# The last softplus third by pairs, the first segment's transfers in two parts, and step inputs made inside the scan

## The chip, the cores and the metric

The kernel runs on one core of a Trainium2 chip. The metric is the device time of one launch in microseconds (us). Times inside the program are counted from the span's start, the first instruction that the profiler recorded. The engines are TensorE (matmuls, PE in the rows), VectorE (DVE), ScalarE (ACT), GpSimd (POOL) and SyncE (SP, which issues the transfers here). Each runs its own list of instructions in order, and they meet only at semaphores.

## The reference

A token embedding (four batch rows of 1101 tokens, 64 features) goes through a gated linear recurrence, a mixture of experts, a selective state space layer and a routed feed-forward layer. The change lies in the third of these:

```
xz = x @ W_in.T;  xc, z = split(xz)
u  = silu(conv(xc) + conv_b)
dt_lo, Bm, Cm = split(u @ W_xproj.T)
dt = softplus(dt_lo @ W_dt.T + b_dt)
for t in steps:
    h = h * exp(dt[t] * A) + (dt[t] * u[t]) * Bm[t]
    y[t] = sum(h * Cm[t])
out = (y + u * D) * silu(z) @ W_out.T
```

The channels are 128, the states 32 for each channel, the steps 1104 with padding.

## The kernel before

Tokens are cut into thirds of 368 columns (`G`), batch rows into two pairs (`NPAIR`). The stage before the scan has six units, u = 0 to 5: unit u is pair u % 2 of third u // 2, so it is 736 columns wide on 128 partitions. A third of both pairs is 1472 wide.

For each unit TensorE makes the convolution (`conv_in`), the gate (`gate_in`), the 16 low-rank step rows (`low_rank`), B (`b_in`), the steps (`dt_in`) and C (`c_in`). B and C share two banks of PSUM: `c_in(u)` waits until B was copied out (`b_ev`), `b_in(u + 1)` until C was (`c_ev`). Low-rank rows and steps share two others. ScalarE applies silu to convolution and gate (`conv_out`, `gate_out`), copies the low-rank rows (`left`) and writes |x + b| of the steps (`magnitude`). VectorE copies B (`b_out`, L1858) and C (`c_out`, L1875), and writes max(x + b, 0) less a constant (`dt_out`, L1868).

The softplus follows once per third: exponential and logarithm on ScalarE (`logarithms`), which need a table load there and another one back to silu; a clamp (`small_part`, L1883) and a maximum with an addition (`large_part`, L1889) on VectorE; a square on ScalarE (`square`); and on VectorE `steps_out`: the series (L1895), the sum, which is the step dt (L1898), and the product dt * u, the step input (L1900, counted by `dt_ready`). For the last third all of this runs after unit 5. Then VectorE zeroes one column of four PSUM banks (L1920), which TensorE waits for before the first spread of steps.

The scan has 12 segments: segment s is batch row s % 4 of third s // 4. A segment has 16 steps (192 in all, t), each of 8 channels. The rows dt and dt * u of a segment are held as three bf16 parts, so that a matmul with a 0/1 matrix can spread a channel's row to its 32 states without loss. The first part is read from the upper halves of the f32 words; the other two are rests that GpSimd computes (`split_first`, L1526, and `split_second`, L1532). SyncE then issues 24 transfers for each segment (L445), 3 parts x 2 arrays x 4 channel blocks, which stack the parts on 96 partitions.

In each step TensorE spreads the input (L798) and the step (L810), ScalarE takes the exponential (decay), VectorE multiplies by B (`input_term`, L1926) and runs two scans (L1944), GpSimd multiplies by C (`output_term`, L1505), and TensorE sums over the states (L828). In every fourth step (t % 4 = 3) the input product is GpSimd's (L1513): ScalarE moves the spread out of PSUM for it (`move_input`, into one array, so the next move waits for the product before). Rings of four buffers hold inputs, states and outputs of the scan.

What sets the order is the code itself: each engine's list stands as written, with these waits.

## Time and profile before

| | |
|---|---|
| time, median of 3 runs | 960.23 us (959.74 to 961.48) |
| profiled execution, its time | 961.51 us |
| its span, first to last instruction | 959.6 us |
| busy over the span | TensorE 765.7, VectorE 762.6, GpSimd 555.0, ScalarE 493.7 us |
| the stage of the six units | about 343 to 411 us |
| the scan | about 411 to 861 us |

A row of the timeline gives the start of an instruction, its length, engine, line, operation, output and inputs with partitions x elements, how many like it stand in a row, and in brackets how long the engine was idle before it and what ended that. The rows name memory by the allocation: `pair_arrays`, `big`, `spread_rows` and `token_weights` are parts of SBUF, `PS` is PSUM. A granted clock of 1.00 is 2.4 GHz, 0.50 is 1.2 GHz.

### The profile page before, as it was taken

The numbers are of one execution on the slowest core, as the hardware profiler recorded it, in microseconds if no ns is written. First come the engines' busy times: TensorE is split into PE (matmuls) and PEld (weight loads), VectorE is DVE, ScalarE is ACT, GpSimd is POOL, SyncE is SP. The second block draws the span as 40 slices with busy tenths as digits, with TensorE's granted clock in tenths as the row PEclk, the third lists the DMA queues.
The fourth block names the chain that finished last, engine by engine and source line by source line (L and its number), as shares of the span: only waits on it lengthen the run. The fifth ranks groups of instructions, "written<-read, shape, count | busy, mean of one in ns | idle before, by whom it ended". The sixth has DMA issues, their size and how long they took to land.

```text
span 959.6 us, 11632 instructions
## 1 busy us (share of the span) xinstructions
PE 765.7 (80%) x3741; PEld 291.7 (30%) x3741; DVE 762.6 (79%) x1116; ACT 493.7 (51%) x1071; POOL 555.0 (58%) x374
## 2 busy tenths in 40 slices
PE   6887366569899989578877888887888888888795
PEld 4443133247544334211211121111211111114463
DVE  1336999989644336799999999999999999994476
ACT  1247330226556566655555566565655555553652
POOL 0021198746610000178999989999999999881200
PEclk9999586659999999866577666667667667659898
DMA  9210000000000000110101101101001011000001
GB/s 385 93 66 1 1 0 0 0 1 3 1 1 1 2 1 1 46 31 18 49 15 34 44 7 46 32 17 49 25 24 48 17 32 48 1 0 1 0 1 48
DMA packets 19931, 28.47 MB, mean 30 GB/s; under 512 B 9759, under 2 KB 18975, under 8 KB 19103
## 3 DMA queue, kind: packets, MB, share of 16 engines
q1 hardware_dynamic: 19871, 27.73, 9.6%
q8 instruction: 30, 0.49, 0.2%
q14 instruction: 30, 0.25, 0.1%
HBM read 13.02 MB, written 1.13 MB: 15 GB/s over the span
## 4 chain that ended last, share of the span: by engine, by line
PE 45%; DVE 31%; issue 13%; ACT 8%; SPq 1%; POOL 1%; DMA 1%; DVEq 0%; ACTq 0%; POOLq 0%
DVE pair_arrays L1944 12%; PE PS L828 7%; PE PS L798 6%; DVE pair_arrays L1926 5%; PE PS L639 5%; PE PS L473 4%; PE PS L810 3%; DVE pair_arrays L1674 3%; ACT token_weights L988 3%; DVE big L1688 2%; PE PS L930 2%; ACT pair_arrays L988 2%; ACT PS L988 2%; PE PS L576 1%; SPq L445 1%
## 5 line engine op out<-in xcount | busy, mean ns | idle before, releaser
L1944 DVE TENSOR_TENSOR_SCAN pair_arrays<-PS,pair_arrays 128x369 f32<-128x369 f32 (+1 forms) x384 | 332.0, 907 | 6.6 <-ACT PS L988 6.6
L1505 POOL TENSOR_TENSOR pair_arrays<-pair_arrays 128x736 f32<-128x736 f32 x192 | 308.9, 1619 | 33.8 <-DVE pair_arrays L1944 32.2
L988 ACT ACTIVATE PS<-PS,A_negative 128x368 f32<-128x368 f32 x384 | 191.3, 538 | 105.7 <-PE PS L810 105.0
L828 PE MATMUL PS<-pair_arrays,weights 128*32 128x368 f32 x768 | 132.8, 714 | 1.0 <-POOL pair_arrays L1505 1.0
L1926 DVE TENSOR_TENSOR pair_arrays<-pair_arrays,PS 128x736 f32<-128x736 f32 x144 | 129.1, 896 | 4.2 <-PE PS L798 3.7
L798 PE MATMUL PS<-spread_rows,token_weights 96*128 96x368 bf16 x192 | 64.0, 425 | 38.6 <-DVE pair_arrays L1926 24.7
L1513 POOL TENSOR_TENSOR pair_arrays<-pair_arrays,token_weights 128x736 f32<-128x736 f32 x48 | 84.0, 1750 | 18.5 <-DVE big L1900 18.5
L798 PE MATMUL PS<-pair_arrays,token_weights 96*128 96x368 bf16 x192 | 68.1, 450 | 26.4 <-DVE pair_arrays L1926 20.2
L1410 POOL TENSOR_TENSOR big<-pair_arrays 128x1104 f32<-128x1104 f32 (+12 forms) x21 | 49.1, 2350 | 68.9 <-DVE pair_arrays L1659 39.5
L533 PE MATMUL PS<-big,weights 128*128 128x368 f32 (+12 forms) x126 | 54.0, 591 | 33.6 <-DVE big L1688 32.5
L810 PE MATMUL PS<-pair_arrays,token_weights 96*128 96x368 bf16 x192 | 68.3, 450 | 8.7 <-DVE pair_arrays L1944 7.4
L810 PE MATMUL PS<-spread_rows,token_weights 96*128 96x368 bf16 x192 | 64.5, 428 | 11.6 <-DVE pair_arrays L1944 10.4
L988 ACT ACTIVATE pair_arrays<-pair_arrays 128x138 f32<-128x138 f32 (+5 forms) x40 | 29.5, 745 | 75.0 <-DVE pair_arrays L1674 67.2
L988 ACT ACTIVATE pair_arrays<-PS,weights 128x368 f32<-128x368 f32 (+1 forms) x72 | 42.0, 592 | 42.7 <-PE PS L930 12.3
L988 ACT ACTIVATE scan_carry<-pair_arrays 128x2 f32<-128x2 f32 x128 | 26.4, 207 | 67.0 <-DVE pair_arrays L1944 67.0
L988 ACT ACTIVATE pair_arrays<-PS,bn_shift,bn_scale 128x736 f32<-128x736 f32 x48 | 43.9, 960 | 30.2 <-PE PS L639 30.2
L1838 DVE TENSOR_TENSOR pair_arrays<-pair_arrays,PS 128x736 f32<-128x736 f32 x24 | 22.1, 920 | 42.8 <-ACT pair_arrays L988 42.8
L639 PE MATMUL PS<-pair_arrays,big 64*64 64x368 f32 x576 | 53.8, 500 | 2.8 <-ACT pair_arrays L988 1.6
L988 ACT ACTIVATE token_weights<-PS 128x736 f32<-128x736 f32 (+2 forms) x57 | 40.8, 715 | 28.4 <-PE PS L798 24.4
L988 ACT ACTIVATE pair_arrays<-PS 64x256 f32<-64x256 f32 (+6 forms) x46 | 19.5, 437 | 64.2 <-PE PS L473 23.6
L1462 POOL TENSOR_TENSOR pair_arrays<-pair_arrays 128x736 f32<-128x736 f32 x5 | 7.1, 1424 | 77.1 <-DVE pair_arrays L1720 77.1
L533 PEld LDWEIGHTS PS<-big,weights 128*128 128x128 f32 x126 | 31.2, 275 | 57.1 <-issue 51.7
(209 smaller groups left out, 1141.6 us busy)
## 6 DMA issues: line engine op xcount, KB each, us to landing
big<-in_x SPq DMA_DIRECT2D x4, 2048.0 KB, 17.3
spread_rows<-pair_arrays SPq DMA_DIRECT2D x96, 46.0 KB, 1.9
pair_arrays<-pair_arrays SPq DMA_DIRECT2D x96, 46.0 KB, 1.9
spread_rows<-big SPq DMA_DIRECT2D x48, 46.0 KB, 1.9
pair_arrays<-big SPq DMA_DIRECT2D x48, 46.0 KB, 1.9
weights<-in_wts SPq DMA_DIRECT2D x1, 2171.5 KB, 18.0
big<-in_wexp SPq DMA_DIRECT2D x1, 1536.0 KB, 6.7
out_h<-big SPq DMA_DIRECT2D x8, 128.0 KB
```

The source lines that it names most:

```text
L473: last = nc.tensor.matmul(PS[:, TOK_BANKS[b][i], 0:nm * V], Wtok[:, q].rearrange("p h o -> p (h o)"), xs[:, b, m0:m0 + nm, q, :], start=(q ...
L533: last = nc.tensor.matmul(PS[:, NG * (n % 2) + k, 0:size], w("ones"), lag_room(n)[:, k * size:(k + 1) * size], start=True, stop=True)
L639: last = nc.tensor.matmul(PS[half((b2 + p) % 2), bank + p, 0:G], weight[half(b2), 64 * b2:64 * b2 + 64], data[half(b2), p, :], start=start ...
L798: last = nc.tensor.matmul(PS[:, 2 + h, 0:G], pick[:, (i // 2) * 128:(i // 2 + 1) * 128], high(stack[seg % 2][1][0:3 * DB, 2 * (i % 2) + h] ...
L810: last = nc.tensor.matmul(PS[:, 4 + 2 * (t % 2) + h, 1:GC], pick[:, (i // 2) * 128:(i // 2 + 1) * 128], high(stack[seg % 2][0][0:3 * DB, 2 ...
L828: last = nc.tensor.matmul(PS[r:r + DB, seg % 2, 0:G], w("ysel")[:, (i // 2) * DB:(i // 2 + 1) * DB], hcbuf[t % NRING][:, h, :], start=Fals ...
L988: return nc.scalar.activation(o, i, fn, **kw)
L1410: nc.gpsimd.tensor_tensor(lag_room(n).rearrange("p (c r) -> p c r", r=L - lag), lag_chunks(q_, p)[:, :, lag:L], lag_chunks(k_, p)[:, :, 0: ...
L1505: nc.gpsimd.tensor_tensor(hcbuf[t % NRING], hbuf[t % NRING], c4(seg).unsqueeze(1).to_broadcast([128, 2, G]), ALU.mult).then_inc(s("hc_read ...
L1513: nc.gpsimd.tensor_tensor(bx[t % NRING], b4(t // NSTEP).unsqueeze(1).to_broadcast([128, 2, G]), moved, ALU.mult).then_inc(s("bx_ready"), 1)
L1926: tt(bx[t % NRING], b4(seg).unsqueeze(1).to_broadcast([128, 2, G]), PS[:, 2:4, 0:G], ALU.mult).then_inc(s("b_used"), 1)
L1944: nc.vector.tensor_tensor_scan(hwide[t % NRING][:, h, c:GC], PS[:, 4 + 2 * (t % 2) + h, c:GC], bwide[t % NRING][:, h, c:GC], 0.0, ALU.mult ...
```

## The change

Four things are changed; the arithmetic and its instructions' kinds stay.

1. The softplus of the last third is done pair by pair, each 736 wide (`STEPS`: third 0, third 1, then third 2 pair 0 and third 2 pair 1). The exponential of pair 0 stands ahead of unit 5's low-rank copy; one table load stands before the magnitude of unit 4 and serves all that follows. The copy of unit 5's C goes from VectorE to ScalarE. Its logarithm goes to another array (`soft2`), which is free by then.
2. The step inputs of the second and the last third leave VectorE. GpSimd makes them, a pair at a time, in the fifth step of segments 0, 1, 3 and 4 of the scan (`step_input`). `dt_ready` counts one for the first third and one for each of these.
3. The first segment's rests go to another array, so GpSimd no longer waits for the last matmuls of the convolution and the gate. SyncE issues the eight unsplit transfers when `dt_ready` is 1, then the sixteen others when the splits are done; in all segments parts are issued in order for both arrays. The second segment's transfers wait for the last sum and for the first segment's transfers, since they write over those arrays.
4. VectorE writes the zero column between the sum of the second third and the last pair's maximum.

```diff
-            for u in range(NPAIR * NG):                          # ScalarE
-                if u and u % 2 == 0:
-                    logarithms(u // 2 - 1)
+                    exp_ln_tables()
+                    exponentials(u // 2 - 1)
+                    logarithms(u // 2 - 1)
+                    silu_tables()
+                if u == NPAIR * NG - 1:
+                    exponentials(2)
                 if u:
                     left(u)
                 if u + 1 < NPAIR * NG:
                     conv_out(u + 1)
                     gate_out(u + 1)
+                if u == NPAIR * NG - 1:
+                    logarithms(2)
+                if u == NPAIR * NG - 2:
+                    exp_ln_tables()
                 magnitude(u)
...
-            logarithms(NG - 1)
-            square(NG - 1)
+            square(2)
+            exponentials(3)
+            logarithms(3)
+            act.wait_ge(s("c_ps"), NPAIR * NG)
+            f(C4[:, 2 * SP:4 * SP].rearrange("q (b t) -> q b t", b=2)[:, :, cols(NG - 1)],
+              PS[:, 6:8, 0:G], ACT.Copy).then_inc(s("c_ev"), 1)
+            square(3)
```

```diff
             for seg in range(NSEG):                              # SyncE
-                sp.wait_ge(s("rest_ready"), seg + 1)
+                if seg == 0:
+                    sp.wait_ge(s("dt_ready"), 1)
+                else:
+                    sp.wait_ge(s("rest_ready"), seg + 1)
                 if seg == 1:
...
+                    sp.wait_ge(s("dt_sum"), NG)
+                    sp.wait_ge(s("stack_in0"), STACKED)
...
-                for a in (1, 0):
-                    for part, rows in enumerate((at(1 + a, seg), rest[a][0], rest[a][1])):
+                for part in range(3):
+                    if seg == 0 and part == 1:
+                        sp.wait_ge(s("rest_ready"), 1)
+                    for a in (1, 0):
+                        rows = rest_of(seg)[a][part - 1] if part else at(1 + a, seg)
```

```diff
             def split_first(seg):                                # GpSimd
                 if seg % B == 0:
-                    pool.wait_ge(s("dt_ready"), seg // B + 1)
+                    pool.wait_ge(s("dt_ready"), 1 + NPAIR * (seg // B))
                 if seg:
                     pool.wait_ge(s(f"stack_in{(seg - 1) % 2}"), STACKED * ((seg - 1) // 2 + 1))
-                else:
-                    pool.wait_ge(s("xc_ps"), NPAIR * NG)
-                    pool.wait_ge(s("z_ps"), NPAIR * NG)
...
+            def step_input(k, p):
+                nc.gpsimd.tensor_tensor(of_pair(at_k(2, k), p), of_pair(at_k(1, k), p), of_pair(at_k(0, k), p),
+                                        ALU.mult).then_inc(s("dt_ready"), 1)
...
+                if t % NSTEP == 4 and t // NSTEP in STEP_SEGMENTS:
+                    step_input(*STEP_SEGMENTS[t // NSTEP])
```

```diff
-            for u in range(NPAIR * NG):                          # VectorE
+            for u in range(NPAIR * NG - 1):
...
-            small_part(NG - 1)
-            large_part(NG - 1)
-            steps_out(NG - 1)
-            dve.wait_ge(s("dt_ready"), NG)
+            series(1)
+            b_out(NPAIR * NG - 1)
+            small_part(2)
+            dt_out(NPAIR * NG - 1)
+            large_part(2)
+            series(2)
+            small_part(3)
+            step_sum(1)
+            column_zero()
+            large_part(3)
+            series(3)
+            step_sum(2)
             dve.wait_ge(s("b_ev"), NPAIR * NG)
-            dve.wait_ge(s("dt_abs"), NPAIR * NG)
-            dve.wait_ge(s("c_ev"), NPAIR * NG)
-            nc.vector.memset(PS[:, 4:8, 0:1], 0.0).then_inc(s("column_zero"), 1)
```

The order of the instructions shows what that makes of three lists. Behind each instruction stand the semaphores that it waits for; line numbers are those of each kernel's own file.

ScalarE before, from the square of the second third to the first move of the scan (`dt_abs`, `dt_exp` and `dt_log` count magnitudes, exponentials and logarithms):

```order
L988 ACTIVATE pair_arrays<-pair_arrays,constants 128x1472 [waits dt_log,dt_low]
L988 ACTIVATE pair_arrays<-PS 64x368 [waits dt_ps,dlo_ps]
L988 ACTIVATE pair_arrays<-PS,weights 128x736 [waits dt_series,dt_ps]
L991 ACT_TABLE_LOAD
L988 ACTIVATE pair_arrays<-pair_arrays 128x1472 [waits dt_abs]
L988 ACTIVATE pair_arrays<-pair_arrays,constants 128x1472 [waits dt_sum,dt_exp]
L988 ACTIVATE pair_arrays<-pair_arrays,constants 128x1472 [waits dt_log,dt_low]
L988 ACTIVATE token_weights<-PS 128x736 [waits x_spread,a_ready]
```

ScalarE now, from the table load before unit 4's magnitude to the copy of C:

```order
L1015 ACT_TABLE_LOAD
L1012 ACTIVATE pair_arrays<-PS,weights 128x736 [waits dt_series,dt_ps]
L1012 ACTIVATE pair_arrays<-pair_arrays,constants 128x1472 [waits dt_log,dt_low]
L1012 ACTIVATE pair_arrays<-pair_arrays 128x736 [waits dt_abs]
L1012 ACTIVATE pair_arrays<-PS 64x368 [waits dt_ps,dlo_ps]
L1012 ACTIVATE pair_arrays<-pair_arrays,constants 128x736 [waits dt_exp]
L1012 ACTIVATE pair_arrays<-PS,weights 128x736 [waits dt_series,dt_ps]
L1012 ACTIVATE pair_arrays<-pair_arrays,constants 128x736 [waits dt_log,dt_low]
L1012 ACTIVATE pair_arrays<-pair_arrays 128x736 [waits dt_abs]
L1012 ACTIVATE pair_arrays<-pair_arrays,constants 128x736 [waits dt_exp]
L1012 ACTIVATE pair_arrays<-PS 128x2x368 [waits c_ps]
```

The table load has moved ahead of unit 4's magnitude, the last third's exponential, logarithm and square have become two each of half the width, and the copy of C stands among them.

VectorE before, from unit 5's B copy (L1858) to the zero column:

```order
L1858 COPY pair_arrays<-PS 128x2x368 [waits b_ps]
L1868 TENSOR_SCALAR pair_arrays<-PS,weights 128x736 [waits dt_large,dt_abs,dt_ps]
L1875 COPY pair_arrays<-PS 128x2x368 [waits c_ps]
L1883 TENSOR_SCALAR pair_arrays<-pair_arrays 128x1472 [waits dt_series,dt_exp]
L1889 SCALAR_TENSOR_TENSOR pair_arrays<-pair_arrays 128x1472 [waits dt_relu,dt_log]
L1895 SCALAR_TENSOR_TENSOR big<-pair_arrays 128x4x368 [waits dt_square]
L1898 TENSOR_TENSOR big<-big,pair_arrays 128x4x368 [waits dt_large,dt_series]
L1900 TENSOR_TENSOR big<-big 128x4x368 [waits dt_sum]
L1920 MEMSET PS 128x4 [waits dt_abs,c_ev,b_ev,dt_ready]
```

VectorE now, from the same copy (L1907) to the last sum:

```order
L1907 COPY pair_arrays<-PS 128x2x368 [waits b_ps]
L1933 TENSOR_SCALAR pair_arrays<-pair_arrays 128x736 [waits dt_series,dt_exp]
L1917 TENSOR_SCALAR pair_arrays<-PS,weights 128x736 [waits dt_large,dt_abs,dt_ps]
L1940 SCALAR_TENSOR_TENSOR pair_arrays<-pair_arrays 128x736 [waits dt_relu,dt_log]
L1954 SCALAR_TENSOR_TENSOR big<-pair_arrays 128x2x368 [waits dt_square]
L1933 TENSOR_SCALAR pair_arrays<-pair_arrays 128x736 [waits dt_series,dt_exp]
L1962 TENSOR_TENSOR big<-big,pair_arrays 128x4x368 [waits dt_large,dt_series]
L1948 MEMSET PS 128x4 [waits c_ev,dt_abs,dt_relu]
L1940 SCALAR_TENSOR_TENSOR pair_arrays<-pair_arrays 128x736 [waits dt_relu,dt_log]
L1954 SCALAR_TENSOR_TENSOR big<-pair_arrays 128x2x368 [waits dt_square]
L1962 TENSOR_TENSOR big<-big,pair_arrays 128x4x368 [waits dt_large,dt_series]
```

The copy of C and the product L1900 are gone from this list, the sum of the second third (the first L1962) has come into it from ahead of the B copy, and the rest has been cut in halves.

GpSimd now, from the first segment's third step (L1555 is the input product, L1547 the output product):

```order
L1547 TENSOR_TENSOR pair_arrays<-pair_arrays 128x736 [waits scanned] x2
L1555 TENSOR_TENSOR pair_arrays<-pair_arrays,token_weights 128x2x368 [waits scanned,x_moved]
L1547 TENSOR_TENSOR pair_arrays<-pair_arrays 128x736 [waits y_added,scanned]
L1577 TENSOR_TENSOR big<-big 128x2x368
L1547 TENSOR_TENSOR pair_arrays<-pair_arrays 128x736 [waits y_added,scanned] x3
```

L1577 is the new product; it stands behind the output product of the segment's fifth step and ahead of three others.

## Rows read from the trace of the kernel before

**Rows 1.** The chain of waits, 391 to 409 (start us, us, what)

```profile
391.93 0.59 SPq L445
...
406.52 1.90 DMA spread_rows<-pair_arrays
...
408.55 0.79 PE PS L798 x2
```

**Rows 2.** The timeline of VectorE, 379 to 413 (start us, us, line, [idle before])

```profile
379.99 1.69 DVE L1900 TENSOR_TENSOR big<-big 128x1472 f32<-128x1472 f32 x1
...
391.58 0.98 DVE L1868 TENSOR_SCALAR pair_arrays<-PS,weights 128x736 f32<-128x736 f32 x1 [0.87 <-ACT pair_arrays L988]
...
398.36 0.92 DVE L1858 COPY pair_arrays<-PS 128x736 f32<-128x736 f32 x1
399.19 0.97 DVE L1868 TENSOR_SCALAR pair_arrays<-PS,weights 128x736 f32<-128x736 f32 x1
...
402.68 0.92 DVE L1883 TENSOR_SCALAR pair_arrays<-pair_arrays 128x1472 f32<-128x1472 f32 x1
...
406.91 1.69 DVE L1898 TENSOR_TENSOR big<-big,pair_arrays 128x1472 f32<-128x1472 f32 x1
408.63 1.69 DVE L1900 TENSOR_TENSOR big<-big 128x1472 f32<-128x1472 f32 x1
...
411.10 0.92 DVE L1926 TENSOR_TENSOR pair_arrays<-pair_arrays,PS 128x736 f32<-128x736 f32 x1 [0.63 <-PE PS L798]
412.35 0.92 DVE L1944 TENSOR_TENSOR_SCAN pair_arrays<-PS,pair_arrays 128x368 f32<-128x368 f32 x1 [0.34 <-ACT PS L988]
```

**Rows 3.** Busy time of each engine, 411 to 861, sum of twelve windows

```profile
sum 450.00, PE 372.37 PEld 83.76 DVE 439.77 ACT 258.28 POOL 416.29; mean PE 31.03 PEld 6.98 DVE 36.65 ACT 21.52 POOL 34.69
```

**Rows 4.** The timeline of GpSimd: its first split, and the fifth segment

```profile
388.50 1.77 POOL L1526 TENSOR_TENSOR pair_arrays<-big 128x368 f32<-128x368 f32 x2 [39.41 <-PE PS L718]
...
578.91 6.34 POOL L1505 TENSOR_TENSOR pair_arrays<-pair_arrays 128x736 f32<-128x736 f32 x4
585.22 1.76 POOL L1513 TENSOR_TENSOR pair_arrays<-pair_arrays,token_weights 128x736 f32<-128x736 f32 x1
```

**Rows 5.** The timeline of ScalarE, 354 to 399, and one later row

```profile
354.69 0.82 ACT L988 ACTIVATE pair_arrays<-pair_arrays 128x736 f32<-128x736 f32 x1
...
389.57 0.77 ACT L988 ACTIVATE big<-PS 128x736 f32<-128x736 f32 x1
390.62 0.87 ACT L988 ACTIVATE pair_arrays<-PS,weights 128x736 f32<-128x736 f32 x1 [0.28 <-PE PS L749]
391.39 1.51 ACT L988 ACTIVATE pair_arrays<-pair_arrays,constants 128x1472 f32<-128x1472 f32 x1
...
396.71 1.28 ACT L991 ACT_TABLE_LOAD   x1
398.01 1.43 ACT L988 ACTIVATE pair_arrays<-pair_arrays 128x1472 f32<-128x1472 f32 x1
...
588.75 0.76 ACT L988 ACTIVATE token_weights<-PS 128x736 f32<-128x736 f32 x1
```

**Rows 6.** The timeline of TensorE's matmuls, 392 to 402

```profile
392.71 0.81 PE L732 MATMUL PS<-big,weights 128*32 128x368 f32 x4 [0.44 <-DVE pair_arrays L1868]
393.45 1.50 PE L742 MATMUL PS<-big,weights 128*128 128x368 f32 x4
394.89 0.89 PE L749 MATMUL PS<-pair_arrays,weights 32*128 32x368 f32 x4
399.33 2.47 PE L757 MATMUL PS<-big,weights 128*128 128x368 f32 x4 [3.56 <-DVE pair_arrays L1858]
```

**Rows 7.** Busy time (x count) by windows; PEclk is the granted clock

```profile
399.00:402.00 3.00, 2.47 (x4) 0.97 (x4) 1.33 (x3) 1.96 (x2) 0.00 (x0) 0.62 0.28 72
...
411.00:424.00 13.00, 10.71 (x33) 2.48 (x31) 11.63 (x14) 6.56 (x16) 10.14 (x9) 0.51 0.04 11
```

**Rows 8.** Page, costliest groups: GpSimd's output product (xcount | busy, mean ns)

```profile
L1505 POOL TENSOR_TENSOR pair_arrays<-pair_arrays 128x736 f32<-128x736 f32 x192 | 308.9, 1619 | 33.8 <-DVE pair_arrays L1944 32.2
```

More of the change, by code:

```diff
@@ new lines, in series, with step_sum @@
+            def series(m):
+                k, p = STEPS[m]
+                dve.wait_ge(s("dt_square"), m + 1)
+                stt(of_pair(at_k(1, k), p), of_pair(soft(0, k), p), 0.8125, of_pair(soft(3, k), p),
+                    ALU.add, ALU.mult).then_inc(s("dt_series"), 1)
+            def step_sum(k):
+                dt = at_k(1, k)
+                dve.wait_ge(s("dt_series"), k + 1 if k < 2 else len(STEPS))
+                dve.wait_ge(s("dt_large"), k + 1 if k < 2 else len(STEPS))
+                tt(dt, dt, soft2(k), ALU.add).then_inc(s("dt_sum"), 1)
@@ L1907, in _ @@
                     large_part(u // 2 - 1)
-                if u > 1 and u % 2:
-                    steps_out(u // 2 - 1)
+                if u == 3:
+                    series(0)
+                    step_sum(0)
+                    dve.wait_ge(s("dt_sum"), 1)
+                    tt(at_k(2, 0), at_k(1, 0), at_k(0, 0), ALU.mult).then_inc(s("dt_ready"), 1)
                 b_out(u)
```

82 lines of the change are left out of this document (48 added, 34 removed).

## The prediction, written before the changed kernel had run

> **What bounds the kernel now.** I read the chain of waits first, to see where the path runs at the place of the change. It leaves the matrix engine there for GpSimd's splits of the first segment and for SyncE's issue of 24 transfers, from 391.93 to the last one at 406.52, which lands at 408.42; then the first spread runs [rows 1]. The timeline of VectorE beside it shows a second path of nearly equal length: its last softplus product starts at 408.63 and takes 1.69, so it ends at 410.32, and the first product of the scan starts at 411.10 [rows 2]. Both have to move for the scan to start earlier; with the transfers alone it would stay near 410.9.
>
> Behind it stands the scan, 411 to 861. In 450.00 us there VectorE is busy 439.77 and GpSimd 416.29 [rows 3]. So VectorE sets the pace, what the start gains should reach the end, and GpSimd has 34 us in hand, of which the change spends some.
>
> **The transfers.** Before, GpSimd's first split started at 388.50 after waiting 39.41 for matrix work [rows 4], since it wrote into an array that matmuls still read, and SyncE waited for both splits. Now the eight unsplit transfers wait for the first step inputs only. These end with the product at 379.99 + 1.69 = 381.68 [rows 2]. From first issue to last landing it was 408.42 - 391.93 = 16.49 [rows 1], and that stays, if the splits are ready when the ninth transfer is due. 23 spacings lie between 391.93 and 406.52, 0.634 each, so it is due at 381.7 + 8 x 0.634 = 386.8. The splits took from 388.50 to 391.93, 3.43; from 381.7 they end at 385.2. So all land at 381.7 + 16.5 = 398.2, 10.2 earlier, and are no longer late.
>
> **ScalarE and TensorE up to the last pair.** The second silu activation of the last unit ends at 389.57 + 0.77 = 390.34. Before, the magnitude of unit 4 followed at 390.62 after a wait for the matrix engine; now the table load stands between. Its row shows 1.28, with the next function at 398.01, 0.02 after its end [rows 5]. So the magnitude starts at 391.64, 1.02 later, and everything hanging on it moves by 1.02: VectorE's bias-and-max op (L1868) from 391.58 to 392.60 [rows 2], the low-rank matmuls from 392.71 to 393.73 [rows 6], the square of the second third from 391.39 to 392.41. The copy that follows L1868 ends at 394.4, and lets the B matmuls of unit 5 go at 394.5; they take 1.50, and the step matmuls start 1.44 after them and take 0.89 [rows 6]: 396.8. On ScalarE the square ends at 393.92, the exponential of pair 0 takes 0.82 [rows 5] to 394.7, and the low-rank copy and the logarithm, at 0.87 each (the magnitude's, which is as wide or wider), end by 396.4. It then waits for the step matmuls, and the magnitude of unit 5 runs 396.85 to 397.72.
>
> The Trainium skill ("ScalarE: Activation LUTs", What ACT_TABLE_LOAD costs) puts a switch at about 2.66 us, a 1.28 us load and a 1.38 us drain. By that figure the load would end 1.38 later, and all of this with it; the row of 398.01 shows no second part. The sum takes 1.28, from the row.
>
> **VectorE's tail.** Before, it did two more products for the second third there (sum and step input), copied B of unit 5 only at 398.36, which kept the last C matmuls until 399.33, when they took 2.47 after 3.56 idle [rows 6]; the granted clock was 0.62 in that stretch [rows 7], so part of it ran at 1.2 GHz and part at 2.4. Their copy came behind that, and five ops of full width ended at 410.32 [rows 2]. Now the series of the second third (1.69) runs from 394.35 to 396.05, B of unit 5 is copied to 396.95, the last C matmuls start at 397.0, and L1868 of unit 5 runs at 397.81, when its magnitude is there, instead of 399.19. It ends at 398.8. What is left, in its order: maximum-and-add of pair 0 (0.92), series (0.92), clamp (0.53), sum of the second third (1.69), zero column (0.06), maximum-and-add of pair 1 (0.92), series (0.92), last sum (1.69), together 7.65. The 0.92 is what this engine's 736-column rows take, 1.69 its 1472-column rows, 0.53 lies just above half of the 0.92 that the full clamp took [rows 2]; half and all of 0.92 bound it, together 0.9 for the two clamps. Rows that need not wait start 0.08 before the one ahead ends (406.91 + 1.69 = 408.60 did wait, and the next started at 408.63); six such overlaps take 0.45 off. End: 398.8 + 7.65 - 0.45 = 406.0.
>
> ScalarE keeps ahead of that at 0.87 an op: square of pair 0 to 398.6, exponential and logarithm of pair 1 to 400.3, the C copy that it takes over from VectorE to 401.1, square of pair 1 to 402.0, wanted at 403.3. The matrix engine then needs that C copy and the transfers: spread (0.79 [rows 1]) to 401.9, ScalarE's move to 402.8, the next spreads by 404.4 with the zero column written at about 402.5, the first decay, half as wide, by 405.3. Before, this chain ran after the zero column and held VectorE to 411.10, then again 0.34 before the first scan [rows 2]. Now it is done when VectorE arrives.
>
> So the first product starts at 406.0 instead of 411.10: 5.1, and the 0.34 goes too: 5.4.
>
> **GpSimd's four products.** Two step-input products per third now run on GpSimd, one 736-column product in each of four segments. The trace shows none in these arrays; its nearest row, the scan's output product, takes 1.62 [rows 8], the input product 1.76 [rows 4]. I take 1.62. Four are 6.5 of the 34 in hand. Behind each are queued three output products and the next input product, which frees the array that ScalarE's next move fills; then the matrix engine spreads from it and VectorE scans. The tightest place is the fifth segment: the four output products there start at 578.91 and the input product follows at 585.22 without a gap, ends at 586.98 [rows 4], and ScalarE's move starts at 588.75 [rows 5]. The margin is 1.77, a product takes 1.62: 0.15 is left, at 1.76 nothing. A late move would stop VectorE by as much. I book 0.2 for all four, with 0 and 7.0 (four times 1.76, nothing absorbed) as ends.
>
> **Sum.** 5.1 + 0.34 - 0.2 = 5.2. The profiled execution took 961.51 with a span of 959.60: 956.3. It lay 1.28 above the median of 960.23, so the median should be 955.0.
>
> **Rivals.**
> 1. The last pair's matmuls run at the lower clock. For: after 3.56 idle the C matmuls took 2.47 for 1.50. Against: the wait ahead of them, 0.44 in the row, grows by the 1.02 to 1.5 only, and the B matmuls took 1.50 behind the shorter one [rows 6]. Price: 0.97 for B and as much in proportion, 0.58, for the steps, 1.5 later: 956.5.
> 2. The clock falls later instead, since the matrix engine no longer sits idle from 402 to 408. In 411 to 424 the granted clock was 0.51 and VectorE idle 13.00 - 11.63 = 1.37 [rows 7]. With 2.4 GHz there about 1 of it goes: 954.0.
> 3. The tail does not get shorter, only the transfers do: the start stays behind VectorE, 410.9 for 411.10, with the 0.34 at most 0.5: 959.7. The rows of the new order speak against it: two 1.69 products and a copy have left VectorE.
> 4. Slower: GpSimd becomes the bound of the scan. Each product stops VectorE by its whole length, as moves and ring buffers come free late: 4 x 1.76 = 7.0 against 5.4, 1.6 slower, 961.8. It decides from 1.35 lost per product. For: no gap at 578.91 to 586.98. Against: the lag needs to pass 1.77 even there, and 34 us are idle in all. Half of it gives 958.3.
> 5. A table switch in this place holds ScalarE for longer than the load: a second part as long as the first, 1.28, would put the magnitude and all behind it back by as much: 956.3. Against: the row of 398.01. Such a second part is what the Trainium skill states on the page named above; its 1.38 would make 956.4, and this trace disagrees.
>
> **How the numbers follow.** Forecast 0.62, rival 1 0.12, rival 2 0.10, rival 3 0.05, rival 4 0.04 in full and 0.05 in part, rival 5 0.02. The executions shown lie between 959.74 and 961.48, so 0.2%, 1.9 us, is about what can be told from no change: faster means under 958.3. Faster is the forecast, rivals 1, 2 and 5 and 0.02 of rival 4 in part, 0.88; within 0.2% are rival 3 and 0.04 of rival 4, 0.09; the 0.03 left of rival 4, at and above its price, I give to slower. Range: rivals 1 and 2, a clamp bound of 0.9 and some GpSimd lag give 953.2 to 957.8.
>
> **What would show it.** Right: the unsplit transfers issued at 381.7 and all landed near 398; the magnitude of unit 4 about 1.0 later; the last C matmuls at about 1.5; VectorE's last sum ending near 406; the first scan product at once behind it; twelve segments of the same length; GpSimd's idle time in the scan smaller by 6.5. Wrong: a wait of VectorE for ScalarE or GpSimd near steps 8 to 12 of segments 0, 1, 3 and 4; a gap between the last sum and the first scan product; transfers that wait for splits.

## The result, and the profile after

The changed kernel took 963.76 us (median of 20 runs, 959.34 to 968.91), the kernel before 960.71 (20 runs, 959.65 to 962.36). The ratio is 1.0027, with an interval from 1.0016 to 1.0038: slower by 0.3%, where 955.0 was predicted. The profiled execution of the changed kernel took 964.38 with a span of 962.6.

The start is as predicted. SyncE, VectorE and ScalarE, in the timeline of the changed kernel (start us, us, engine, line, [idle before]):

```profile
381.45 5.03 SPq L469 DMA_DIRECT2D spread_rows<-big  x8
386.53 10.10 SPq L469 DMA_DIRECT2D spread_rows<-pair_arrays  x16
...
390.09 1.28 ACT L1015 ACT_TABLE_LOAD   x1
391.38 0.88 ACT L1012 ACTIVATE pair_arrays<-PS,weights 128x736 f32<-128x736 f32 x1
...
404.02 1.69 DVE L1962 TENSOR_TENSOR big<-big,pair_arrays 128x1472 f32<-128x1472 f32 x1
405.63 0.92 DVE L1996 TENSOR_TENSOR pair_arrays<-pair_arrays,PS 128x736 f32<-128x736 f32 x1
406.57 0.92 DVE L2014 TENSOR_TENSOR_SCAN pair_arrays<-PS,pair_arrays 128x368 f32<-128x368 f32 x1
...
869.46 0.54 DVE L2020 TENSOR_TENSOR big<-big,PS 128x368 f32<-128x368 f32 x1 [2.60 <-PE PS L852]
```

The first scan starts at 406.57 without an idle time ahead of it; before it was 412.35 [rows 2]. That is 5.78 earlier. (The first step inputs end 0.26 earlier in this execution, at code that the change doesn't touch, so some 5.5 are the change's.) But the last product of the scan starts at 869.46, and in the kernel before at 866.32:

```profile
866.32 0.54 DVE L1950 TENSOR_TENSOR big<-big,PS 128x368 f32<-128x368 f32 x1 [2.60 <-PE PS L828]
```

From first scan to last product it is 453.97 before and 462.89 after: the scan has become 8.9 longer, against a gain of 5.8 ahead of it. Where the 8.9 stand is in the view of waits, VectorE in the scan (what waited, for whom: us in total, times, longest). Before:

```profile
DVE pair_arrays L1944 <- ACT PS L988: 6.6, 25, 0.3
DVE pair_arrays L1926 <- PE PS L798: 3.0, 4, 0.9
```

After:

```profile
DVE pair_arrays L1996 <- PE PS L822: 12.1, 16, 1.0
DVE pair_arrays L2014 <- ACT PS L1012: 6.0, 23, 0.3
```

VectorE waits for TensorE's input spread 16 times and not 4, 9.1 us more. The sixteen are of two kinds.

**Sixth steps (12 waits, 8.4 us).** In a segment's fifth step TensorE issues the two spreads, then `start_y` (L841; L817 before), then the eight state sums of the first two steps (L852; L828 before), and only then the spread that VectorE needs for its sixth step. TensorE in the changed kernel, and VectorE's wait behind it:

```profile
607.92 1.43 PE L841 MATMUL PS<-big,D_diagonal 128*128 128x368 f32 x2
609.29 1.46 PE L852 MATMUL PS<-pair_arrays,weights 128*32 128x368 f32 x8
610.68 0.66 PE L822 MATMUL PS<-pair_arrays,token_weights 96*128 96x368 bf16 x2
...
611.37 0.92 DVE L1996 TENSOR_TENSOR pair_arrays<-pair_arrays,PS 128x736 f32<-128x736 f32 x1 [0.78 <-PE PS L822]
```

The kernel before, at two sixth steps, one with a wait of VectorE (0.94, at 423.24) and one without:

```profile
419.66 1.43 PE L817 MATMUL PS<-big,D_diagonal 128*128 128x368 f32 x2
421.02 1.46 PE L828 MATMUL PS<-pair_arrays,weights 128*32 128x368 f32 x8
422.41 0.80 PE L798 MATMUL PS<-spread_rows,token_weights 96*128 96x368 bf16 x2
...
609.00 0.78 PE L817 MATMUL PS<-big,D_diagonal 128*128 128x368 f32 x2
609.72 1.24 PE L828 MATMUL PS<-pair_arrays,weights 128*32 128x368 f32 x8
610.89 0.50 PE L798 MATMUL PS<-pair_arrays,token_weights 96*128 96x368 bf16 x2
```

The same ten matmuls stand between 419.66 and 422.41 (2.75) or between 609.00 and 610.89 (1.89). By windows, these two places and the one of the changed kernel (PEclk is the third number from the end):

```profile
418.35:423.20 4.85, 4.85 (x17) 1.52 (x18) 3.95 (x5) 2.24 (x6) 4.85 (x5) 0.50 0.07 17
...
608.34:611.40 3.06, 3.05 (x16) 1.00 (x16) 2.80 (x5) 1.93 (x6) 3.06 (x4) 1.00 0.01 3
```

```profile
606.70:611.40 4.70, 4.70 (x18) 1.47 (x18) 3.92 (x6) 2.35 (x8) 4.70 (x5) 0.54 0.00 2
```

At 1.2 GHz (granted 0.50) the block makes VectorE wait, at 2.4 GHz (1.00) it does not. The seven traces here in which the block stands in one piece have 84 such places: at the 54 where the block, from `start_y` to that spread, was granted 0.50 to 0.57, VectorE waited 0.33 to 0.94, and at the 30 granted 1.00 it never did. Before, four segments met it at the low level; from the fifth on the levels fell so that it was met at the high one. After, all twelve met it at the low level.

**Products (4 waits, 3.7 us).** In segments 0, 1, 3 and 4 VectorE waits once more, 0.85 to 1.05 each. The chain of waits of the changed kernel at the first of them:

```profile
421.85 1.21 POOL big L1577
423.06 0.50 issue
423.56 1.64 POOL pair_arrays L1547
425.19 0.04 issue
425.23 1.44 PE PS L852 x4
426.68 0.49 PE PS L822 x2
427.16 0.02 issue
427.19 0.04 DVE pair_arrays L1996
```

L1577 is the new product. The output product of the sixth step (L1547) comes behind it, TensorE's sums need that output in the middle of their block, and the spread for VectorE stands behind the sums. The waiter is TensorE, not ScalarE's move.

The 8.9 are then worked out from the rows: 5.4 from sixth steps (8.4 - 3.0), 3.7 from products, 0.3 less for ScalarE, 0.1 of rest. (One of the 25 waits for ScalarE before, 0.34, stands ahead of the first scan [rows 2] and is part of the 5.78.)

### The profile page after: what moved, and what is told of

Same layout as the page of the kernel before. It is cut to its first block, busy times and chain, and to the rows that moved or that the text cites. A ratio compares the mean times of both kernels' runs of the same rounds, so it can differ in the third digit from the quotient of the medians.

```text
span 962.6 us, 11643 instructions
## 1 busy us (share of the span) xinstructions
PE 771.2 (80%) x3741; PEld 292.8 (30%) x3741; DVE 759.1 (79%) x1116; ACT 496.0 (52%) x1075; POOL 561.4 (58%) x378
## 4 chain that ended last, share of the span: by engine, by line
PE 43%; DVE 30%; issue 13%; ACT 7%; POOL 5%; DMA 0%; DVEq 0%; POOLq 0%; ACTq 0%
DVE pair_arrays L2014 11%; PE PS L852 6%; DVE pair_arrays L1996 5%; PE PS L822 5%; PE PS L663 5%; PE PS L497 4%; POOL pair_arrays L1547 3%; DVE pair_arrays L1723 3%; PE PS L834 3%; ACT pair_arrays L1012 2%; DVE big L1737 2%; ACT token_weights L1012 2%; PE PS L954 2%; PE PS L600 1%; ACT PS L1012 1%
## 5 line engine op out<-in xcount | busy, mean ns | idle before, releaser
L1547 POOL TENSOR_TENSOR pair_arrays<-pair_arrays 128x736 f32<-128x736 f32 x192 | 308.9, 1617 | 34.8 <-DVE pair_arrays L2014 33.3
L1996 DVE TENSOR_TENSOR pair_arrays<-pair_arrays,PS 128x736 f32<-128x736 f32 x144 | 129.7, 901 | 12.1 <-PE PS L822 12.1
L852 PE MATMUL PS<-pair_arrays,weights 128*32 128x368 f32 x768 | 132.3, 731 | 1.3 <-POOL pair_arrays L1547 1.2
L1555 POOL TENSOR_TENSOR pair_arrays<-pair_arrays,token_weights 128x736 f32<-128x736 f32 x48 | 83.9, 1748 | 21.1 <-DVE big L1962 21.1
L822 PE MATMUL PS<-pair_arrays,token_weights 96*128 96x368 bf16 x192 | 69.5, 458 | 24.9 <-DVE pair_arrays L1996 18.8
L834 PE MATMUL PS<-pair_arrays,token_weights 96*128 96x368 bf16 x192 | 69.6, 458 | 9.8 <-DVE pair_arrays L2014 9.0
L1012 ACT ACTIVATE pair_arrays<-PS 64x256 f32<-64x256 f32 (+7 forms) x47 | 20.3, 444 | 63.1 <-PE PS L497 23.2
```

Source lines behind the costliest of these rows:

```text
L822: last = nc.tensor.matmul(PS[:, 2 + h, 0:G], pick[:, (i // 2) * 128:(i // 2 + 1) * 128], high(stack[seg % 2][1][0:3 * DB, 2 * (i % 2) + h] ...
L834: last = nc.tensor.matmul(PS[:, 4 + 2 * (t % 2) + h, 1:GC], pick[:, (i // 2) * 128:(i // 2 + 1) * 128], high(stack[seg % 2][0][0:3 * DB, 2 ...
L852: last = nc.tensor.matmul(PS[r:r + DB, seg % 2, 0:G], w("ysel")[:, (i // 2) * DB:(i // 2 + 1) * DB], hcbuf[t % NRING][:, h, :], start=Fals ...
L1012: return nc.scalar.activation(o, i, fn, **kw)
L1547: nc.gpsimd.tensor_tensor(hcbuf[t % NRING], hbuf[t % NRING], c4(seg).unsqueeze(1).to_broadcast([128, 2, G]), ALU.mult).then_inc(s("hc_read ...
L1555: nc.gpsimd.tensor_tensor(bx[t % NRING], b4(t // NSTEP).unsqueeze(1).to_broadcast([128, 2, G]), moved, ALU.mult).then_inc(s("bx_ready"), 1)
```

## The experiments

Theory A: what was missed are the products, which hold up the scan through the sums. Theory B: the start's gain is also lost, because the scan falls elsewhere against the clock's levels and meets the block of `start_y` and sums at the low one.

The kernel before, run again beside each group of these kernels, had medians of 960.59 to 961.83. So a difference between two kernels of different groups holds to about 1 us. Each ratio is to the kernel before of the same group.

**No later products.** The changed kernel without the four products in the scan; the step inputs of the second and the last third are left out.

```diff
...
-                if t % NSTEP == 4 and t // NSTEP in STEP_SEGMENTS:
-                    step_input(*STEP_SEGMENTS[t // NSTEP])
```

> The changed kernel with the four step-input products of the scan left out, so the step inputs of the second and last third are not computed; all else as in the changed kernel. Theory A (the products hold up the scan: the output products behind each come 1.74 us later, TensorE's state sums wait for them, its next spread is late and VectorE stops, 0.85 to 1.05 each in the changed kernel's trace): those four waits, 3.7 together, go, and with them whatever the disturbance did to the clock pattern; the scan is as long as before and the start is 5.4 earlier: about 955. Theory B (the earlier start alone shifts the scan against TensorE's clock, so VectorE waits about 0.7 at the sixth step of all twelve segments instead of four): only the 3.7 go, the eight further waits stay: about 960, no faster than before.

Measured: 957.64 us (957.28 to 959.64), ratio 0.9974 [0.9965, 0.9983]. VectorE's waits:

```profile
DVE pair_arrays L2012 <- ACT PS L1012: 7.0, 27, 0.3
DVE pair_arrays L1994 <- PE PS L822: 4.2, 6, 0.9
```

6.1 of the changed kernel's time hang on the products, more than the 3.7 of the waits right behind them: the sixth-step waits fell from 12 to 6 too. And 2.6 of the predicted gain are still missing without any product.

**Products in the scan, start as before.** The kernel before, with its second and third step inputs made in the scan as in the change.

```diff
...
-                tt(at_k(2, k), dt, at_k(0, k), ALU.mult).then_inc(s("dt_ready"), 1)
+                if k == 0:
+                    tt(at_k(2, k), dt, at_k(0, k), ALU.mult).then_inc(s("dt_ready"), 1)   # VectorE
...
+                if t % NSTEP == 4 and t // NSTEP in STEP_SEGMENTS:                    # GpSimd
+                    step_input(*STEP_SEGMENTS[t // NSTEP])
...
```

> The kernel before, with only the four products moved from VectorE into the scan on GpSimd; transfers and softplus as before. The start hardly moves, since the transfers land at the same time (by at most 0.5). Theory A: four waits of about 0.9 in the product segments, 963.5 to 964.5, and the sixth-step waits as before or more where the pattern of the clock is broken (up to 5 more, 969). Theory B: the start is unmoved, so the sixth-step waits stay at four; only the 3.7 come on top, 964.

Measured: 969.82 us (967.14 to 971.02), ratio 1.0096 [1.0083, 1.0108], some 6 above the 964 of both theories and just above the 969 that theory A allowed for a broken pattern of levels. VectorE waits 10 times in the scan for TensorE:

```profile
DVE pair_arrays L1936 <- PE PS L798: 9.5, 10, 1.8
```

That is 6.5 more than the 3.0 before, where four waits of 0.9 would be 3.6, and the scan is 460.79 long for 453.97. (This profiled execution took 967.14.) Seven of the ten are sixth steps, 5.2 us, and three are behind products, 4.3. So theory B, which kept the four, misses too. The start is unmoved: in both kernels the first scan stands 32.36 behind the start of VectorE's product for the first third (378.87 here, 379.99 before), the first step input. Still the sixth-step waits went from four to seven, so the products shift the levels as well.

**One product of 368 columns a segment.** The changed kernel, with the products cut into segments and put behind the output product of step 14, in segments 2 to 9.

```diff
...
-                if t % NSTEP == 4 and t // NSTEP in STEP_SEGMENTS:
-                    step_input(*STEP_SEGMENTS[t // NSTEP])
+                if t % NSTEP == 14 and 2 <= t // NSTEP < NSEG - 2:
+                    step_row(t // NSTEP + 2)
```

> The changed kernel with the same step inputs made one batch row at a time, half as wide: one in each of segments 2 to 9, behind the output product of the fifteenth step, where GpSimd is idle for 1.22 us before its next instruction. One such product should take about 0.9 and hide there. Theory A: no wait for GpSimd is left, 955. Theory B: 960, with sixth-step waits in most segments.

Measured: 956.78 us (955.87 to 958.85), ratio 0.9966 [0.9954, 0.9978]: as without products. The six waits left are all at sixth steps:

```profile
DVE pair_arrays L2018 <- ACT PS L1012: 7.0, 27, 0.3
DVE pair_arrays L2000 <- PE PS L822: 4.1, 6, 0.9
```

**The later products on VectorE.** The changed kernel with both of them back in VectorE's list, each behind its third's sum, and none on GpSimd.

```diff
...
                 tt(dt, dt, soft2(k), ALU.add).then_inc(s("dt_sum"), 1)
+                if k:
+                    dve.wait_ge(s("dt_sum"), k + 1)
+                    tt(at_k(2, k), dt, at_k(0, k), ALU.mult).then_inc(s("dt_ready"), 1)
```

> The changed kernel with the two later step-input products back on VectorE, behind each sum ahead of the scan; none on GpSimd. Both are 1.69 and stand on VectorE's path: the start comes 5.4 - 3.4 = 2.0 earlier than before. Theory A: 958.5. Theory B: the scan starts at another place of the clock pattern than in the changed kernel and before, so its length may lie anywhere between the two, 957 to 964; the number of sixth-step waits tells.

Measured: 962.24 us (959.91 to 965.68), ratio 1.0017 [1.0002, 1.0031]. The scan starts at 408.54, which is 3.5 later than in the changed kernel when both are counted from the start of their first step input (30.30 and 26.84). It has no product in it, and yet ten sixth-step waits:

```profile
DVE pair_arrays L1997 <- PE PS L822: 6.8, 10, 0.9
```

Theory A expected 958.5. Put those 3.5 on the two kernels before it, which have six such waits each, and it would be 960.2 to 961.1; the measured time is 1 to 2 above that. The count of these waits goes 4, 12, 6, 6, 10 over before, after, no products, one a segment and products on VectorE, and TensorE's list in the scan is the same in all five. That speaks for theory B but doesn't prove it. The next three take the block itself apart.

**`start_y` issued earlier, in the changed kernel.**

```diff
-                if i == 0:
-                    start_y(seg)
...
                 spread_step(t)
+                if t == 1:
+                    start_y(0)
+                if t % NSTEP == 9 and t // NSTEP < NSEG - 1:
+                    start_y(t // NSTEP + 1)
```

> The changed kernel, with the first multiplication of each segment's output sum (start_y, which TensorE issues just ahead of the state sums of that segment's first two steps) issued earlier: behind the tenth step of the segment before, for the first segment behind its second step. In the changed kernel VectorE waits for TensorE 16 times in the scan, 12.1 us in all: 12 times at a segment's sixth step, where start_y and the sums stand ahead of the spread that VectorE needs (8.4 us of it), and 4 times behind the products (3.7). Theory B (the sixth-step waits, which the position of the low clock decides, eat what the start gains): the 12 waits go, 963.8 - 8.4 = 955.4 us, 954 to 957. Theory A (the products alone are what the prediction missed): the sixth-step waits were covered elsewhere and the four product waits stay, so little changes: 961 to 964.

Measured: 956.32 us (955.66 to 959.21), ratio 0.9963 [0.9951, 0.9975]: 7.4 faster than the changed kernel, by a move of two matmuls a segment. The twelve waits of 0.7 are gone. Three of 0.47 are new, the first at 493.08, where the sums wait 0.61 for GpSimd's output product behind the splits. The four product waits stayed, 0.74 once and 1.65 to 1.83 otherwise, where they were 0.85 to 1.05. So the two kinds of wait seem not to be independent: where VectorE has waited at the sixth step, the product holds it up less. With the products in the kernel before, it waited for them 0 and 0.87 behind sixth-step waits of 0.94 and 0.89, 1.63 behind one of 0.47, and 1.82 behind none. The longest here:

```profile
426.12 0.92 DVE L1998 TENSOR_TENSOR pair_arrays<-pair_arrays,PS 128x736 f32<-128x736 f32 x1 [1.83 <-PE PS L822]
```

**`start_y` earlier, one product a segment.** The same edit in the kernel with 368-column products.

> The kernel of the experiment with one product a segment, with start_y issued earlier in the same way. It had 6 waits, all at sixth steps, 4.1 us, and 956.8 us. Theory B: they go, 956.8 - 4.1 = 952.7 us, 951.5 to 954. Theory A: no product waits were left in it and so nothing is left to win: 956 to 957.5. Taken with the kernel before that has start_y issued earlier too, it also shows the start's gain in scans without these waits: 5.2 us by the prediction's sum, which theory B keeps.

Measured: 950.87 us (949.1 to 954.33), ratio 0.9901 [0.9883, 0.9919]. It is 1% faster than the kernel before, and below the 951.5 to 954 of theory B. VectorE's waits in the scan:

```profile
DVE pair_arrays L2020 <- ACT PS L1014: 3.4, 13, 0.3
DVE pair_arrays L2002 <- PE PS L822: 0.9, 2, 0.5
DVE pair_arrays L2020 <- POOL pair_arrays L1549: 0.2, 1, 0.2
```

The waits for ScalarE halved as well, which wasn't expected. It isn't the clock's mean that changed: over the scan it is granted 0.65, as in the changed kernel (windows from the start of each scan to some 8 to 11 us before its end, of this kernel, then of the changed one):

```profile
405.00:846.00 441.00, 372.45 (x1527) 86.52 (x1528) 435.32 (x532) 256.81 (x680) 420.68 (x288) 0.65 0.12 29
```

```profile
405.00:858.00 453.00, 373.87 (x1520) 84.46 (x1520) 434.78 (x530) 256.15 (x677) 418.23 (x282) 0.65 0.12 28
```

And a fifth step at the low level holds no one up any longer; TensorE of this kernel, where the spread follows 1.39 behind the start of the sums and VectorE has no wait:

```profile
412.38 1.46 PE L850 MATMUL PS<-pair_arrays,weights 128*32 128x368 f32 x8
413.77 0.79 PE L822 MATMUL PS<-spread_rows,token_weights 96*128 96x368 bf16 x2
```

**`start_y` earlier in the kernel before.**

> The kernel before, with start_y issued earlier in the same way and nothing else. Its profile had four sixth-step waits (2.8 us) and one wait at the first product, which is the start's and stays. Theory B: 960.6 - 2.8 = 957.8 us, 957 to 958.5, and so a smaller gain than the same edit gives the changed kernel. Theory A: 960 to 961.

Measured: 957.03 us (955.91 to 958.0), ratio 0.9962 [0.995, 0.9973]. The four waits are gone: 3.7 to 4.1 less by the medians of the kernel before, for 2.8 expected. Its scan was granted 0.63 in the mean, less than the 0.67 before, and VectorE waits for TensorE nowhere in it. With the block apart on both sides, the new start and the products in rows are worth 957.03 - 950.87 = 6.2, where the prediction's sum had 5.2. So the start's gain is real and reaches the end once nothing in the scan eats it.

**The scan's start put off.** The kernel with one product a segment, with four more multiplications on VectorE ahead of the scan.

```diff
+            for _ in range(4):
+                step(tt(hbuf[3], b4(0).unsqueeze(1).to_broadcast([128, 2, G]), c4(0).unsqueeze(1).to_broadcast([128, 2, G]), ALU.mult))
```

> The kernel with one product a segment, with four more multiplications of 736 columns on VectorE just ahead of the scan (some 0.92 us each, 3.7 us; their result is not used). It asks whether the scan's length hangs on when it starts. Theory A: the time grows by what was added: 956.8 + 3.7 = 960.5 us, 960 to 961, with the same six waits. Theory B: the scan starts elsewhere against the clock's levels and its waits are others in number (not 6): the time is off from 960.5 by more than 1 us, to either side.

Measured: 964.79 us (962.12 to 968.69), ratio 1.0040 [1.0022, 1.0057], 8.0 above the kernel without them. The delay was mis-sized: the four took 5.21 together, not 3.7.

```profile
406.13 5.21 DVE L2027 TENSOR_TENSOR pair_arrays<-pair_arrays 128x736 f32<-128x736 f32 x4
```

So 962.0 is what theory A would give, and 2.8 are over. In the traces 1.6 of them stand in the scan, which is 457.66 long for 456.04, with nine waits for TensorE and not six:

```profile
DVE pair_arrays L2000 <- PE PS L822: 6.6, 9, 0.9
```

Another 1.25 is an offset of this execution, whose first step input starts at 380.23 for 378.98. The first scan stands at 412.33, that of the kernel before at 412.35 (32.10 and 32.36 behind the first step input), and in both the first seven segments meet the block at the same levels, four low and three high; they part from the eighth on.

**Put off, with `start_y` earlier.** The same delay in the kernel of 950.87.

> The kernel with one product a segment and start_y issued earlier, with the same four multiplications on VectorE ahead of the scan as in the delayed kernel before it; those took 5.2 us there and not 3.7. Theory B: what made the scan's length hang on its start was the block of start_y and sums at the sixth step; with that block apart, a later start costs what it takes, 950.9 + 5.2 = 956.1 us, 955 to 957.2, and the scan is as long as without the delay, within 1 us. Rival (the clock's levels reach VectorE in other ways as well): off from 956.1 by more than 1.5 us.

Measured: 956.34 us (955.32 to 957.52), ratio 0.9951 [0.9935, 0.9966]: 5.5 for a delay of 5.2, as theory B has it, with no wait for TensorE in the scan at all. The scan is 450.42 long, though, 1.1 more than without the delay, where at most 1 was expected: the waits for ScalarE are 5.2 and not 3.4. So the delay adds 2.5 of waits for TensorE with the block in one piece and none with it apart; the scans' lengths by themselves, 1.6 and 1.1 more, hardly tell the two cases apart.

**No later products, `start_y` earlier.**

> The changed kernel without its four later products (the step inputs of the second and third thirds of the columns are then not computed) and with start_y issued earlier. Beside the kernel with one product a segment and start_y earlier (950.9 us) it gives the price of eight products of 368 columns in a scan that has no sixth-step waits. Theory A' (a product is free where GpSimd has idle time ahead of the next output product, at the end of a segment): 950 to 951.5. Rival (each product costs what of it GpSimd can't hide, some 0.3 us): 948 to 949.

Measured: 950.8 us (949.07 to 951.17), ratio 0.9887 [0.9869, 0.9904]. The kernel with the eight products of 368 columns took 950.87, in another group, and its scan was 449.30 long, this one 449.73: in the scan the products cost nothing.

**Four products of 736 columns at step 12, `start_y` earlier.**

```diff
-                if t % NSTEP == 4 and t // NSTEP in STEP_SEGMENTS:
+                if t % NSTEP == 12 and t // NSTEP in STEP_SEGMENTS:
```

> The changed kernel with start_y issued earlier (956.3 us), with its four products of 736 columns behind the output product of step 12 of the same segments in place of step 4. At step 4 GpSimd is behind from the four split subtractions and has no idle time until the ninth step; from there on it waits 1.2 us in every four steps. Theory A' (a product costs what exceeds that idle time, and at step 4 nothing is idle): 4 x (1.74 - 1.2) = 2.2 us at most, 951 to 953.5 us, and product waits of VectorE under 0.6 us. Rival (the width decides: 736 columns are too many anywhere): 955 to 957.

Measured: 953.26 us (952.86 to 954.65), ratio 0.9919 [0.9905, 0.9933]: 3.1 less than at step 4, 2.5 more than none, with five waits of VectorE for TensorE, 2.3 in all and 0.7 at most, in the segment behind the product; under 0.6 was expected. So the place alone is worth 3.1. The other 2.5 are the price of the full width at step 12 over half of it at step 14; no run takes width and place apart there. GpSimd in the kernel before shows why (second segment; step 4's output product is the first of the three at 464.70):

```profile
455.24 1.55 POOL L1526 TENSOR_TENSOR pair_arrays<-big 128x368 f32<-128x368 f32 x2
...
458.33 1.55 POOL L1532 TENSOR_TENSOR pair_arrays<-pair_arrays 128x368 f32<-128x368 f32 x2
...
464.70 4.75 POOL L1505 TENSOR_TENSOR pair_arrays<-pair_arrays 128x736 f32<-128x736 f32 x3
469.91 1.61 POOL L1505 TENSOR_TENSOR pair_arrays<-pair_arrays 128x736 f32<-128x736 f32 x1 [0.46 <-DVE pair_arrays L1944]
...
479.29 1.61 POOL L1505 TENSOR_TENSOR pair_arrays<-pair_arrays 128x736 f32<-128x736 f32 x1 [1.22 <-DVE pair_arrays L1944]
```

From the splits on, GpSimd runs without a gap to 469.45: it is behind, and a product at step 4 falls into that. Only after it are there 1.2 of idle time in every four steps. A product of 0.97 fits into that, one of 1.74 is half a microsecond too long.

**The transfers in one part again.** The kernel of 950.87, SyncE waiting for both splits ahead of all 24.

```diff
-                if seg == 0:
-                    sp.wait_ge(s("dt_ready"), 1)
-                else:
-                    sp.wait_ge(s("rest_ready"), seg + 1)
+                sp.wait_ge(s("rest_ready"), seg + 1)
```

> The kernel with one product a segment and start_y issued earlier (950.9 us), with the first segment's transfers in one part again: SyncE waits for both splits before it issues the first of the 24. Its profile had the first eight issued from 379.78 and the others from 384.86 on, to about 395. Issued all from 384.86 they end 5.1 us later and land near 401.9; the spread, ScalarE's move (0.8), the next spreads and the first decay (1.0) then reach VectorE's first scan about 0.7 us late, and nothing before it: 950.9 + 0.7 = 951.6 us, 950.5 to 952.7, and a wait of VectorE for ScalarE of 0.5 to 1.0 us ahead of the first scan. So of the 5.8 us by which the scan starts earlier, the transfers' two parts hold under 1. Rival (the transfers' landing bounds the start): the whole 5.1 us, 956 us.

Measured: 950.17 us (949.02 to 958.58), ratio 0.9903 [0.9873, 0.9932]. No loss. The expectation took 384.86 for the end of the splits, but that is where the ninth transfer was due; the splits end 1.8 earlier. So the 24 go from 383.27 to 398.46 here, and VectorE's first scan has no wait:

```profile
383.27 5.03 SPq L466 DMA_DIRECT2D spread_rows<-big  x8
388.34 10.12 SPq L466 DMA_DIRECT2D spread_rows<-pair_arrays  x16
```

```profile
404.18 0.92 DVE L1999 TENSOR_TENSOR pair_arrays<-pair_arrays,PS 128x736 f32<-128x736 f32 x1
405.13 0.92 DVE L2017 TENSOR_TENSOR_SCAN pair_arrays<-PS,pair_arrays 128x368 f32<-128x368 f32 x1
```

Issuing in two parts adds nothing. What is left to have moved the transfers is that the splits no longer wait for matrix work; that was not undone by itself.

**All scans side by side** (first scan and last product from the timelines; "own" is the length less VectorE's waits between them, which include 0.2 for GpSimd in the changed kernels with `start_y` earlier; a wait of 0.34 ahead of the first scan itself, in the three rows of the kernel before, is not counted):

| kernel | first scan | last product | length | waits for TensorE | for ScalarE | own |
|---|---|---|---|---|---|---|
| before | 412.35 | 866.32 | 453.97 | 3.0 (4) | 6.3 | 444.7 |
| after | 406.57 | 869.46 | 462.89 | 12.1 (16) | 6.0 | 444.8 |
| after, no products | 407.17 | 863.26 | 456.09 | 4.2 (6) | 7.0 | 444.9 |
| before, products in the scan | 411.23 | 872.02 | 460.79 | 9.5 (10) | 6.8 | 444.5 |
| after, one product a segment | 405.82 | 861.86 | 456.04 | 4.1 (6) | 7.0 | 444.9 |
| the same, put off | 412.33 | 869.99 | 457.66 | 6.6 (9) | 6.6 | 444.5 |
| after, products on VectorE | 408.54 | 865.85 | 457.31 | 6.8 (10) | 6.0 | 444.5 |
| before, `start_y` earlier | 411.20 | 861.85 | 450.65 | 0 | 5.8 | 444.9 |
| after, `start_y` earlier | 405.24 | 861.38 | 456.14 | 7.3 (7) | 3.9 | 444.7 |
| one product a segment, `start_y` earlier | 404.90 | 854.20 | 449.30 | 0.9 (2) | 3.4 | 444.8 |
| the same, put off | 410.12 | 860.54 | 450.42 | 0 | 5.2 | 445.0 |
| no products, `start_y` earlier | 406.44 | 856.17 | 449.73 | 0.5 (1) | 4.4 | 444.6 |
| products at step 12, `start_y` earlier | 405.36 | 858.11 | 452.75 | 2.3 (5) | 5.0 | 445.3 |
| one product a segment, `start_y` earlier, one transfer part | 405.13 | 854.40 | 449.27 | 0.9 (2) | 3.4 | 444.8 |

VectorE's own work is the same within 1 us in all of them. All that differs is when the scan starts and what VectorE waits for in it. The executions differ by up to 2.3 already ahead of the scan (the first step input starts between 378.03 and 380.33), which is why start and length are compared apart.

## Why the prediction was wrong

- **What bounds.** "VectorE sets the pace, what the start gains should reach the end" is the sentence that failed. It was read from busy times, 439.77 of 450.00 [rows 3]. Of the 10.2 left, 9.6 were waits in the scan, four of 0.9 at most and 25 of 0.3 at most; nothing in the sum asked what decides whether the four occur in four segments or in twelve, so a longer scan stood in it at nothing. In the changed kernel this cost 5.4 (8.4 against 3.0). Of that, 1.1 came with the new start alone (4.2 without products, 3.0 before), 4.2 more with the products. With the block apart on both sides the gain does reach the end, 6.2.
- **The transfers.** Right in their times (381.7 and 381.45 for the first), but the two parts are not needed for the gain; an earlier split is enough.
- **ScalarE and TensorE.** Right: with the table load, the magnitude starts at 391.38, predicted 391.64, and the 0.26 is the offset of this execution. Rival 5 fell with the row of 1.28, the next function standing 0.01 behind its end. The Trainium skill ("ScalarE: Activation LUTs", What ACT_TABLE_LOAD costs) adds a drain of 1.38 us to the load; this row, like the one before the change, shows none.
- **VectorE's tail.** Right: the last sum ends at 404.02 + 1.69 = 405.71, predicted 406.0. Rival 1 fell: the last C matmuls took 1.50. Rival 3 fell.
- **GpSimd's four products.** Booked at 0.2, with 7.0 as the far end; they cost 3.7 in direct waits, and 5.5 where the sixth-step waits are out of the way (956.32, and 950.87 with the products cut and moved). The step looked at one waiter behind a product, ScalarE's move, and at one segment; there it found 0.15 of margin. TensorE's sums, which need the very next output product, were not asked. The prediction's sign of being wrong, a wait of VectorE near steps 8 to 12 of these segments, was there, at the tenth step (427.19 in the first), but for TensorE. The same row [rows 4] had the sign: four output products and an input product without a gap mean that GpSimd is behind there. The length was short by a little too, 1.74 for 1.62. Rival 4 had the mechanism in part, with another waiter, and 1.76 for a product that cost 0.93 in direct waits here.
- **Rival 2** expected a gain of 1 at the scan's start from a clock that falls later. From 405 to 418 the granted clock was 0.56, for 0.51 in the first 13 us before [rows 7], and the first sixth step waited 0.59 for 0.94: a few tenths. That the levels decide waits was right; at the later segments they took more than that.
- **The sum** with what was measured: a start of -5.8, sixth steps +5.4, products +3.7, ScalarE's waits -0.3, the rest +0.1 give +3.1, and the two profiled executions stand 2.9 apart.
- **What stays open.** Which segments meet the block at the low level isn't explained. The block makes VectorE wait only while it is in one piece, and both the start and the products shift the levels. Counted from the first step input, the first scan stands at 26.84 in the changed kernel, in the one without products and in the one with a product a segment: low in all twelve segments, in six, and in the same six. At 32.36 it stands in the kernel before and in the same with products: low in four and in seven. Why the kernel before settled at the high level from its fifth segment on and the changed one didn't was not found.

## What to carry to other kernels

A busy share near 98% doesn't say that a gain ahead of a loop will reach its end: list the waits left in the loop, and ask of each what decides that it happens in this turn and not in that. Where an engine runs at two clock levels, look in its list for the longest run of instructions ahead of one that somebody waits for, sized at the lower level, and cut it apart; here that gave 3.7 us in the kernel before and 7.4 in the changed one. When work is handed to an engine with idle time in total, put it where the idle time stands, in pieces that fit one gap (here four products cost 5.5 at step 4, 2.5 at step 12, and eight halves at step 14 nothing), and follow every reader of the instructions queued behind it.

## What the runs showed of the hardware

- The mean granted clock did not decide the scan's length: 0.65 went with 462.89 and with 449.30 us, 0.63 with 450.65. The matmuls were the same; in the two short scans two of them in each segment were issued earlier. What made VectorE wait was the block of ten matmuls where it took 2.75 (granted 0.50) and not 1.89 (1.00).
- The same program comes out differently: the changed kernel's 20 runs lie over 9.6 us, those of the kernel before over 2.7. Its time goes with its mean granted clock, 959.3 to 960.8 us at 0.774 to 0.779, 967.4 and 968.9 at 0.761 and 0.760. Other kernels here don't show that: with the products on VectorE, 959.9 came at 0.761 and 962.1 at 0.781.
- GpSimd's multiplication of 736 columns took 1.73 to 1.79 as the new product and as the input product, and 1.60 to 1.66 as the output product; one of 368 columns took 0.96 to 0.97.
